# Six of eight shared-FFN groups moved behind the experts, choices summed by two adds, gate folded into the last shared weights

## The edit

Two shared groups instead of four come ahead of the experts, six behind them. The late groups are no longer a loop; they alternate between two buffers for the activation, and TensorE does the last product of a group between the two halves of the next one's first products. GpSimd multiplies the last shared weights by the gate once, for each batch, ahead of tile step 17, so VectorE adds TensorE's result to x directly. The sum over four choices is an add of two 512-column halves, then an add of two 256-column halves, where it was a reduction with a strided read. The number of blocks of an expert comes from rounding, in place of a compare and a reduction over 1024 columns. The table is made ahead of the early groups' other work.

```diff
-        EARLY = GROUPS // B
+        EARLY = 2
@@ SyncE, pair loads of the tail
-                ge(sp, s["y_sum_d"], n - 3)
+                ge(sp, s["y_half_d"], n - 3)
@@ GpSimd
+            def gate_weights():
+                gp.wait_ge(s["shared_in"], 48)
+                gp.wait_ge(s["modrow_done"], B)
+                gp.wait_ge(s["gate_steps"], 4 * B)
+                for b in range(B):
+                    for j in range(KD):
+                        gp.tensor_tensor(ws2_gated[:, b, j, :], ws2_sb[:, j, :], modrow[:, b, 3, :], ALU.mult)\
+                            .then_inc(s["ws2_gated_d"], 1)
+            over_tiles(gp, step, {TB + 1: gate_weights})
@@ TensorE, shared_down
-                    ge(pe, s["z_gated_d"], 4 * g + (t - banks + 1))
+                    ge(pe, s["x2_d"], 4 * g + (t - banks + 1))
-                        ... ws2_sb[:, hc, :]
+                        ... ws2_gated[:, b, hc, :]
@@ TensorE, the tail
-            with pe.Fori(EARLY // 2, GROUPS // 2) as i:
-                regs = {}
-                for p in range(2):
-                    g, turn = Count(pe, i, 2, p, regs), Count(pe, i, 1, 1, regs)
-                    shared_up(g, p, turn, 0, late)
-                    shared_up(g, p, turn, 1, late)
-                    shared_down(g, late, 4)
+            for g in range(EARLY, GROUPS):
+                shared_up(g, g % 2, g // 2 + 1, 0, late[g % 2])
+                if g > EARLY:
+                    shared_down(g - 1, late[(g - 1) % 2], 4)
+                shared_up(g, g % 2, g // 2 + 1, 1, late[g % 2])
+            shared_down(GROUPS - 1, late[(GROUPS - 1) % 2], 4)
@@ VectorE, shared_out
-                    ge(dve, s["x2_d"], n - 1)
-                    dve.tensor_tensor(z_gated[:, t % 2, :], ps[:, 4 + t % banks, 0:D], modrow[:, b, 3, :], ALU.mult)\
-                        .then_inc(s["z_gated_d"], 1)
-                    ge(dve, s["z_gated_d"], n + 1)
-                    dve.tensor_tensor(x_of(n), x_of(n), z_gated[:, t % 2, :], ALU.add).then_inc(s["x2_d"], 1)
+                    dve.tensor_tensor(x_of(n), x_of(n), ps[:, 4 + t % banks, 0:D], ALU.add).then_inc(s["x2_d"], 1)
@@ VectorE, blocks of each expert
-                dve.tensor_tensor(more[:, :, :], count[:, :].unsqueeze(2).to_broadcast([P, E, NT]), block_starts[:, :, :],
-                                  ALU.is_gt).then_inc(steps, 1)
+                dve.tensor_scalar(near[:, :], count[:, :], 1.0 / P, (P - 1) / (2.0 * P), ALU.mult, ALU.add).then_inc(steps, 1)
                 dve.wait_ge(steps, 3)
                 dve.tensor_copy(tail_i[:, :], tail[:, :]).then_inc(s["tail_i_d"], 1)
-                dve.tensor_reduce(blocks[:, :], more[:, :, :], AX.X, ALU.add).then_inc(steps, 1)
+                dve.tensor_scalar(rounded[:, :], near[:, :], WHOLE, None, ALU.add).then_inc(s["rounded_d"], 1)
+                dve.wait_ge(s["rounded_d"], 1)
+                dve.tensor_scalar(blocks[:, :], rounded[:, :], WHOLE, None, ALU.subtract).then_inc(steps, 1)
@@ VectorE, order of the early part
             shared_act(0, [1])
-            shared_out(0, 0)
+            blocks_of_experts()
+            shared_out(0)
             shared_act(1, [0])
-            blocks_of_experts()
+            experts_of_blocks()
+            rows_of_blocks()
             shared_act(1, [1])
-            experts_of_blocks()
-            shared_out(1, 0)
-            for g, part in ((2, rows_of_blocks), (3, table_out)):
-                shared_act(g)
-                part()
-                shared_out(g, 0)
+            table_out()
+            shared_out(1)
@@ VectorE, the tail
-                dve.tensor_reduce(y_sum[:, t, :], pr[:, t, :, :].rearrange("p k d -> p d k"), AX.X, ALU.add).then_inc(s["y_sum_d"], 1)
+            def sums_of_choices(k, pair):
+                for t in (2 * pair, 2 * pair + 1):
+                    dve.wait_ge(pr_in[t], 16 * (k + 1))
+                    ge(dve, s["y_sum_d"], 4 * k + t - 1)
+                    dve.tensor_tensor(y_half[:, t % 2, :, :], pr[:, t, 0:2, :], pr[:, t, 2:4, :], ALU.add).then_inc(s["y_half_d"], 1)
+                for t in (2 * pair, 2 * pair + 1):
+                    n = 4 * k + t
+                    dve.wait_ge(s["y_half_d"], n + 1)
+                    ge(dve, s["y_gated_d"], n - 3)
+                    dve.tensor_tensor(y_sum[:, t, :], y_half[:, t % 2, 0, :], y_half[:, t % 2, 1, :], ALU.add)\
+                        .then_inc(s["y_sum_d"], 1)
+            for k in range(GROUPS):
+                g = k + EARLY
+                sums_of_choices(k, 0)
+                if g < GROUPS:
+                    shared_act(g, [0], late[g % 2], 1)
+                sums_of_choices(k, 1)
+                if EARLY < g <= GROUPS:
+                    shared_out(g - 1, 4)
+                if g < GROUPS:
+                    shared_act(g, [1], late[g % 2], 1)
```

More of the change, by code:

```diff
@@ L45 @@
 NOWHERE = 1 << 20
+WHOLE = float(1 << 23)
 EPS = 1e-5
@@ L203, in adaln_kernel @@
         ws2_sb = sb("ws2_sb", [P, KD, D])
+        ws2_gated = sb("ws2_gated", [P, B, KD, D])
         modrow = sb("modrow", [P, B, 4, D])
@@ L217, in adaln_kernel @@
         choice_no = sb("choice_no", [P, TOPK])
-        block_starts = sb("block_starts", [P, E, NT])
         block_no = sb("block_no", [P, 2])
@@ L259, in adaln_kernel @@
         count = sb("count", [P, E]); tail = sb("tail", [P, E]); tail_i = sb("tail_i", [P, E], I32)
-        more = view(E, NT); blocks = sb("blocks", [P, E]); blocks_upto = sb("blocks_upto", [P, E])
+        near = view(E); rounded = view(E); blocks = sb("blocks", [P, E]); blocks_upto = sb("blocks_upto", [P, E])
         past = sb("past", [P, 2, E]); past_blocks = sb("past_blocks", [P, 2, E])
@@ L274, in adaln_kernel @@
         act_s = view(KD, 4 * P)
-        z_gated = k_exp
         early = (h2g, gate_s, act_s)
@@ L292, in weights_view @@
             return next_part(w13_area, w13_end, dims)
-        pr = weights_view(4, TOPK, D); y_sum = weights_view(4, D); y_gated = weights_view(2, D)
+        pr = weights_view(4, TOPK, D); y_half = weights_view(2, 2, D); y_sum = weights_view(4, D); y_gated = weights_view(2, D)
         out_t = weights_view(4, D)
-        late = (h2g_late, weights_view(KD, 4 * P), weights_view(KD, 4 * P))
+        gate_late = weights_view(KD, 4 * P)
+        late = [(h2g_late, gate_late, weights_view(KD, 4 * P)) for _ in range(2)]
         ps = ctx.enter_context(nc.psum_tensor("ps", [P, 8, 512], F32))
@@ L309, in adaln_kernel @@
             e_rec_d weight_d token_d meta_d slot_i_d
-            count_mm table_steps tail_i_d wide_d table_mm table_d
-            g_mm u_mm gate_s_d act_s_d z_mm z_gated_d x2_d
+            count_mm table_steps rounded_d tail_i_d wide_d table_mm table_d
+            g_mm u_mm gate_s_d act_s_d z_mm ws2_gated_d x2_d
             xbT_mm xbT_d up_mm gate_d actb_d actT_mm actT_d down_mm yb_d wt_d nthc_d dest_d
-            y_sum_d y_gated_d out_d""".split()
+            y_half_d y_sum_d y_gated_d out_d""".split()
         s = {n: sem(n) for n in names}
@@ L496, in _ @@
             gp.iota(choice_no[:, :], [[1, TOPK]], base=0, channel_multiplier=0, allow_small_or_imprecise_dtypes=True)
-            gp.iota(block_starts[:, :, :], [[0, E], [P, NT]], base=0, channel_multiplier=0, allow_small_or_imprecise_dtypes=True)
             gp.iota(block_no[:, :], [[P, 2]], base=0, channel_multiplier=1, allow_small_or_imprecise_dtypes=True)
@@ L535, in step @@
                     scatter_rows(t4, range(2))
-            over_tiles(gp, step)
+            def gate_weights():
[7 more added lines that the diff above has]
+            over_tiles(gp, step, {TB + 1: gate_weights})
             gp.wait_ge(s["tail_i_d"], 1)
@@ L643, in shared_down @@
             def shared_down(g, part=early, banks=2):
-                act = part[2]
+                act, b = part[2], g // (GROUPS // B)
                 ge(pe, s["act_s_d"], 2 * g + 2)
                 for t in range(4):
-                    ge(pe, s["z_gated_d"], 4 * g + (t - banks + 1))
+                    ge(pe, s["x2_d"], 4 * g + (t - banks + 1))
                     for hc in range(KD):
-                        mm = pe.matmul(ps[:, 4 + t % banks, 0:D], act[:, hc, t * P:(t + 1) * P], ws2_sb[:, hc, :],
+                        mm = pe.matmul(ps[:, 4 + t % banks, 0:D], act[:, hc, t * P:(t + 1) * P], ws2_gated[:, b, hc, :],
                                        start=(hc == 0), stop=(hc == KD - 1))
@@ L745, in _ @@
                 shared_up(g, g % 2, g // 2 + 1, 0)
+                pe.wait_ge(s["ws2_gated_d"], 2 * B)
                 shared_down(g - 1)
[L747 to L754, removed]
-                shared_up(g, g % 2, g // 2 + 1, 1)
+                shared_up(g, g % 2, g // 2 + 1, 1)
+            pe.wait_ge(s["wide_d"], 4)
+            for h in range(2):
+                for m in range(2):
+                    mm = pe.matmul(ps[:, 6, (2 * m + h) * P:(2 * m + h + 1) * P], wide[:, h, m, :], ident[:, :],
```

(18 more changed lines are left out.)

## What the kernel has to compute

```python
mod = (silu(c) @ wmod).reshape(2, 6, 1, 256)       # sa, ca, ga, sb, cb, gb; one set for each batch
# |ga| and |gb| are kept at 0.25 or more, with their sign
h = layernorm(x) * (1 + ca) + sa
x = x + ga * attention(h, w, w_out)                # 2 batches of 2048 tokens
h = layernorm(x) * (1 + cb) + sb
# experts: for each token the 4 best of 32
y[token] += swiglu(h[token], W1[e], W2[e], W3[e]) * weight      # hidden size 128
z = swiglu(h, Ws1, Ws2, Ws3)                                     # shared FFN, hidden size 256
out = x + gb * (y + z)
# swiglu(x, w1, w2, w3) = silu(x @ w1) * (x @ w3) @ w2
```

## The kernel as it stood

| | |
|---|---|
| measured, median of 3 | 783.67 us |
| profiled execution | 784.13 us, span 782.5 us |
| mean granted TensorE clock | 0.964 |
| busy share PE, DVE, ACT, POOL | 86%, 76%, 50%, 50% |

### Its profile

One profiled execution on the slowest core, in us unless ns is written; L12 is line 12 of the kernel. 1 busy time (PEld: TensorE's weight loads), 2 busy tenths in 40 slices (PEclk: granted clock), 3 DMA queues, 4 the chain that ended last, 5 costly groups with the idle time before them and its releaser, 6 DMA issues.

```text
span 782.5 us, 19327 instructions
## 1 busy us (share of the span) xinstructions
PE 676.3 (86%) x4501; PEld 499.2 (64%) x4502; DVE 594.8 (76%) x2556; ACT 391.6 (50%) x1016; POOL 387.5 (50%) x464
## 2 busy tenths in 40 slices
PE   6788888988889888887898999999999999995660
PEld 4455655665556666555456888888888888853330
DVE  2986999999999999998576565656565556549996
ACT  2353555565555555555411666666666666620000
POOL 3014345454445544454541566666666566645554
PEclk9997999999999999999999999999999999997875
DMA  8996111111111111113363554454545455349884
GB/s 291 308 304 218 50 57 70 70 63 64 61 62 72 67 61 63 57 70 125 105 209 118 172 160 152 154 157 156 159 157 159 142 163 160 115 158 305 264 265 136
DMA packets 73826, 111.52 MB, mean 143 GB/s; under 512 B 11446, under 2 KB 56379, under 8 KB 73792
## 3 DMA queue, kind: packets, MB, share of 16 engines
q1 hardware_dynamic: 58144, 73.20, 30.8%
q0 software_dynamic: 14592, 36.87, 12.7%
q10 hardware_dynamic: 1056, 1.05, 0.4%
HBM read 63.47 MB, written 51.78 MB: 147 GB/s over the span
## 4 chain that ended last, share of the span: by engine, by line
PE 68%; ACT 9%; DVE 8%; issue 8%; DMA 3%; POOL 2%; SPq 0%; DVEq 0%; POOLq 0%; ACTq 0%
PE ps L768 17%; PE ps L790 9%; PE ps L664 6%; ACT work L814 4%; PE ps L783 4%; PE ps L615 4%; PE ps L626 4%; PE ps L639 4%; DVE w L1225 4%; PE ps L659 4%; PE ps L609 3%; PE ps L672 3%; ACT work L850 3%; PE ps L777 2%; PE ps L729 2%
## 5 line engine op out<-in xcount | busy, mean ns | idle before, releaser
L548 POOL DMA_INDIRECT pair_rows<-work,dest x160 | 157.4, 984 | 123.1 <-issue 95.3
L519 POOL DMA_INDIRECT slots<-row,slot_i x128 | 127.5, 996 | 112.7 <-DVE slot_i L1097 86.2
L768 PE MATMUL ps<-w,work 128*128 x640 | 164.8, 380 | 0.9 <-ACT work L887 0.5
L768 PEld LDWEIGHTS ps<-w,work 128*128 128x128 f32 x640 | 120.9, 190 | 19.0 <-issue 2.9
L1213 DVE COPY work<-ps 128x128 f32<-128x128 f32 x160 | 46.7, 292 | 75.5 <-PE ps L777 73.4
L814 ACT ACTIVATE work<-ps 128x1024 f32<-128x1024 f32 x64 | 65.9, 1032 | 61.6 <-PE ps L615 61.6
L790 PE MATMUL ps<-w2e,work 128*128 x320 | 95.8, 381 | 0.7 <-DVE work L1213 0.5
L894 ACT ACTIVATE work<-ps,wt 128x256 f32<-128x256 f32 x160 | 75.9, 474 | 14.5 <-PE ps L790 2.2
L884 ACT ACTIVATE work<-ps 128x128 f32<-128x128 f32 x160 | 44.4, 278 | 62.6 <-PE ps L768 62.6
L887 ACT COPY work<-ps 128x256 f32<-128x256 f32 x160 | 59.6, 372 | 16.5 <-PE ps L783 8.7
L664 PE MATMUL ps<-wT,work 128*128 128x512 f32 x128 | 62.8, 614 | 1.5 <-DVE work L1107 1.5
(11 more groups left out here) (179 smaller groups left out, 1378.0 us busy)
## 6 DMA issues: line engine op xcount, KB each, us to landing
work<-slots SPq DMA_DIRECT2D x160, 136.0 KB
w<-pair_rows SPq DMA_DIRECT2D x32, 512.0 KB, 4.6
w2e<-in_L_ffn_W_dram SPq DMA_DIRECT2D x1, 4096.0 KB, 24.0
h2T_dram<-work SPq DMA_DIRECT2D x32, 128.0 KB
out_dram<-w SPq DMA_DIRECT2D x32, 128.0 KB, 3.8
x_all<-in_L_attn_x_dram SPq DMA_DIRECT2D x3, 1280.0 KB, 13.0
work<-h2T_dram SPq DMA_DIRECT2D x6, 512.0 KB, 4.5
pair_rows<-work,dest POOLq DMA_INDIRECT x160
```

The source lines that it names most:

```text
L519: gp.indirect_dma_start(slots, bass.IndirectOffsetOnAxis(ap=slot_i[:, tile.p, k:k + 1], axis=0), row[:, tile.p, :], None).then_inc(scatter ...
L548: gp.indirect_dma_start(pair_rows, bass.IndirectOffsetOnAxis(ap=dest[:, q, :], axis=0), yb[:, q % 4, :], None, bounds_check=N * TOPK - 1, ...
L768: mm = pe.matmul(ps[:, 2 + q % 2, 0:2 * HE], xbT[:, q, j, :], w13[:, ds(e, 1), j, :].rearrange("p o n -> p (o n)"), start=(j == 0), stop=( ...
```

## Timing with the edit

Change in run time: -1.5%.

The changed kernel took 771.25 us (median of 4 runs, 770.74 to 775.32), against 784.15 us before it (median of 4); the ratio is 0.9845, with a 95% interval of 0.9809 to 0.9881.

What follows compares the result with a forecast made beforehand. The prediction held the clearing ahead of the block loads, and in the tail transfers (73 us) once VectorE's work shrank, to be the bounds; 783.7 - 9.5 - 10.5 gave about 763.5 us, forecast as 763, range 753 to 773.

Steps and rivals of the forecast that it cites:

- the tail: Stretch from the first pair loads at 695 us to the end: some 10 us gained, last transfer near 768 us.
- the first stretch: Between the last attention tile and the expert blocks: block loads start near 411.5 us, 10.5 us gained, less about 1 us.
- The table that is made earlier: Ahead of the blocks: the table comes at once, no longer behind a group, so GpSimd's clearing begins near 395 us.
- TensorE's 21.3 us: Between attention and the blocks: two groups leave, 2 x (7.03 + 3.62) us less for TensorE, not all of it gained.
- the clearing: GpSimd clears the tails before the block loads: from near 395 to near 409.5 us, about 2 us more for landing.
- The price of the gap: Ahead of the blocks: about 1 us off for a possible TensorE clock dip and four gating products on GpSimd in attention.
- In the tail VectorE sets the pace: VectorE's 79.2 us of work, of 87 us between 695 and 782, falls to about 56 us.
- transfers next at 73 us: In the tail: 23.1 MB of pair rows, output and later groups at 316 GB/s take 73 us, to near 768 us.
- 62 us for TensorE: In the tail: six shared groups of 10.4 us each at full clock.
- the two adds: In the tail on VectorE: contiguous adds of 512 and 256 columns, about 0.68 and 0.45 us, 36 us for 32 tiles.
- The last tiles: At the end of the tail: the last tile's gate, addition and store add about 4 us behind the transfers.

## Afterwards

### Why the prediction was right on the time and wrong on the tail

The forecast was 763 us, in a range of 753 to 773, and the kernel took 771.25 us: inside the range, near its slow end, and 12.9 us faster than before in place of some 20. That it still lies inside is in part luck: the tail gave 8 us less than forecast, and the first stretch 3 us more.

**The main cause.** The kernel is faster because TensorE has two shared groups less between attention and the expert blocks. From attention's last product to the last block's scatter the time fell from 305.7 to 294.8 us, 10.9 us. With four early groups again, and all other parts of the change kept, that stretch was 304.8 us, the whole kernel 779.56 us, and its ratio to the kernel before 0.9935 in place of 0.9845. The move brings about 7 us in all (in the profiles 10 us in that stretch, less 3.7 us that the tail grew from 81.6 to 85.3 us). The table that is made earlier gives nothing by itself: with it and four early groups the block loads started 7.4 us earlier behind attention's last product, and TensorE still took up the first block 37.4 us behind it, in place of 37.1 us before the change and 23.7 us after it. The remaining 5 us come from the other parts, by a tail of 81.6 us in place of 87.4 with four groups on either side of the experts.

**First stretch: the mechanism was right, the size a little low.** It was said that TensorE's 21.3 us would not be gained in full, since the block loads also wait until the tails are cleared, and that the loads would start 10.5 us earlier. The trace shows this: the table was ready at 404.9 us and the loads started at 412.86 us, behind the clearing. Counted from attention's last product they came 13.4 us earlier (21.5 us behind it, in place of 34.9). The term that was too large is the clearing: from its last scatter's end GpSimd was reckoned to need some 16 us, and 2 us more to the loads; it took 11.9 and 3.2 us. That this profile shows only 9.25 us is since its attention ended 4.1 us later. Of this 2.1 us stood there at attention's second tile, ahead of anything new in its steps; other profiles with the same code have between 1.6 us less and 2.6 us more there than the kernel before. From attention's last product to the last scatter all six profiles of kernels with two early groups agree within 0.9 us (294.1 to 294.9 us).

**The price of the gap was 2.5 us, not part of 1 us.** About 1 us was allowed for a dip of TensorE's clock and for the four gating products on GpSimd. TensorE idled 7.84 us, and the granted clock was 0.54 between 410 and 420 us, close to the lower level of 1.2 GHz, half of 2.4. The first four first-weight products of a block took 2.07 us, where four take 0.86 us later in the same kernel. From the first block load to the last scatter the kernel needed 273.3 us, against 270.8 before; counted from TensorE's first transposes it is 271.1 us, against 268.6 before and 267.4 with four early groups, where no gap stands ahead of them. The Trainium skill, "TensorE: Matmul & The Clock Gate", section "Part 1: The HAM clock gate", has the array's clock fall to half after idling and rise again with work; the trace agrees, at 0.54 granted and those 2.07 us. No run closed the gap alone, so the clock as its price is read from these rows and not shown by an experiment. The gating products moved attention from 2.10 to 2.83 us behind the kernel before, 0.7 us.

**The tail is the step that failed.** It was said that "In the tail VectorE sets the pace", and so VectorE's smaller work, with transfers next at 73 us, was to give 10 us; it gave 2.1 us. The forecast had 77 us for the tail, 73 for the transfers and 4 behind them; it took 85.3 us. The last pair load landed 75.8 us into it, and 9.5 us followed. Three things were wrong in it.

First, the bound that lies behind VectorE was reckoned as a single one. TensorE's six groups come every 10.3 us. The first group's 16 first-weight instructions still ran ahead of the tail, but all the others begin only when the first pair rows have been added up: VectorE's order puts these sums ahead of the first activation product, and TensorE waits 4.2 us for it, to 7.1 us into the tail, and then runs its next 8 instructions in 6.43 us in place of 3.4. It is on the chain to 743 us, and behind it there are eight tiles to load, sum, gate and store, 30 us. The sum counted 62 us for TensorE, dropped it as smaller than the transfers' 73 us, and so missed that the last eight tiles stand behind the groups in VectorE's program.

Second, the transfers were nearly as slow as that, and the kernel before had already been close to them: 291 to 331 GB/s in six of its first eight stretches of 10 us or less, 236 and 239 in the other two, against 270 to 333 GB/s in the changed kernel's first six. The runs show the bounds one behind the other. With half of the pair rows' bytes the tail was 82.6 us, on TensorE's chain. With half of TensorE's instructions it was 84.6 us, on the pair loads, the last of which landed 75.0 us into it; so TensorE's chain only comes out as long as the loads do, and taking it away gives nothing. With both it was still 78.4 us, with VectorE busy 48.65 of 50 us. And with the old strided reduction in the changed kernel it was 84.8 us, and the ratio 0.9845, unchanged: VectorE's saving bought nothing there that these runs can show.

Third, the two adds were sized at 0.68 and 0.45 us and took 0.902 and 0.514 us in the mean; 43.6 us in all, where 36 us were forecast. The fastest of them took 679 and 410 ns, so the size was right for an add alone. The rest comes from adds that run beside GpSimd's two operations. These took 844 and 801 ns beside the adds, and 728 and 726 ns when the strided reduction was put back, with the same work. That is 10.5 us for VectorE over 32 tiles and 6.1 us for GpSimd. The Trainium skill, "SBUF — State Buffer", section "Who interferes with whom", says that a VectorE instruction with two SBUF inputs contends with a GpSimd instruction that reads SBUF, and that a reduction never does on this chip; these rows agree with both: the reductions took 1879 to 1948 ns in the kernel before, and GpSimd's operations 726 and 725 ns in the mean beside them.

**The last tiles.** 4 us were allowed behind the last transfer, from its landing to the end. The last pair load landed at 764.15 us, and the end came 9.5 us later: two adds, then GpSimd's operations for two tiles to 769.3 us, then the store.

The two profiled executions differ by 8.8 us: 13.4 us less ahead of the block loads, 2.5 us more in the blocks, 2.1 us less in the tail, and 4.1 us more in attention. Of the 4.1 us, 0.7 us came with the gating products and 2.1 us at the second tile; the other 1.3 us came in attention's last tiles, with a granted clock of 0.68 and 0.64 from 375 to 385 us where it was 1.00 before, and two of the six profiles with two early groups lack it. Without these 3.4 us, which the change doesn't account for, it is 12.3 us; the medians differ by 12.9 us.

What stays open: what bounds the tail when both TensorE's instructions and the pair rows' bytes are halved. VectorE and GpSimd were the busy engines there, but whether it is their contention alone or also the order of VectorE's program was not shown; no run took the contention away while both other bounds were halved. How much each of the two adds, the folded gate and the two activation buffers brings of the other 5 us was not separated either.

### What to carry to other kernels

Before a saving on the busiest engine is booked, add up every other queue of the stretch in its program order, with the work that must stand behind its last instruction, and not only its busy time: here TensorE's 62 us became 85 us with what was tied around them, the loads with the work behind the last one came to the same, and the saving on VectorE vanished. Where work is moved from a full stretch to a tail, look at what the full stretch waits for next (here the clearing, at 21.5 us) and at what idling the moving engine costs it. And an add with two inputs in SBUF beside a busy GpSimd is to be priced from rows in which both run, as it may take a third longer and slow the other too.

### What the runs showed of the hardware that had not been expected

Two-input adds on VectorE and GpSimd's tensor operations stretched each other, from 410 to as much as 947 ns for 256 columns and from 679 to 1222 ns for 512, and GpSimd's from 717 to 1174 ns; VectorE's adds with one input in PSUM (412 ns in the mean) and its reductions (1879 to 1948 ns) did not change. An attention stage with the same instructions ended between 386.7 and 392.4 us in the profiles of kernels that have the same code there, so a single profile's milestones are to be compared from a common point inside it.
